# The sum of two gathered operands: in the gather's DMA or in TensorE's transposes (two-layer relational GNN)

## The edit

In the second stage the gather from agg1 goes into xe, as the gather from x does in the first stage, with no adding and without waiting for the stored loop product; it waits for the transposes that last read its slot. TensorE waits for both buffers of a tile and transposes both into the same PSUM bank, the second pair accumulating onto the first: four transposes per tile instead of two.

```diff
             def gather_rows(l, t):
-                if l == 0:
-                    if t >= TE:
-                        pool.wait_ge(e[0]["tr"], t - TE + 1)
-                    pool.indirect_dma_start(out=xe[:, t % TE], out_offset=None, in_=x[:, :],
-                                            in_offset=bass.IndirectOffsetOnAxis(ap=src_i[:, t:t + 1], axis=0)
-                                            ).then_inc(e[0]["row"][t % TE], 16)
-                else:
-                    pool.wait_ge(e[1]["pe"][t % TE], 16 * (t // TE + 1))
-                    pool.indirect_dma_start(out=pe_t[:, t % TE], out_offset=None, in_=agg1[:, :],
-                                            in_offset=bass.IndirectOffsetOnAxis(ap=src_i[:, t:t + 1], axis=0),
-                                            compute_op=ALU.add).then_inc(e[1]["row"][t % TE], 16)
+                el = e[l]
+                if t >= TE:
+                    pool.wait_ge(el["tr"], t - TE + 1)
+                pool.indirect_dma_start(out=xe[:, t % TE], out_offset=None, in_=(x if l == 0 else agg1)[:, :],
+                                        in_offset=bass.IndirectOffsetOnAxis(ap=src_i[:, t:t + 1], axis=0)
+                                        ).then_inc(el["row"][t % TE], 16)
...
                 if l == 0:
                     pe.wait_ge(el["z"], t + 1)
-                    tile = xe[:, s]
+                    tiles = [xe[:, s]]
                 else:
+                    pe.wait_ge(el["pe"][s], 16 * (turn + 1))
                     pe.wait_ge(el["row"][s], 16 * (turn + 1))
-                    tile = pe_t[:, s]
+                    tiles = [pe_t[:, s], xe[:, s]]
                 after(pe, el["lo"], t)
-                for i in range(KH):
-                    last = pe.matmul(psT[0][:, i * P:(i + 1) * P], tile[:, i * P:(i + 1) * P], ident[:],
-                                     start=(i == 0), stop=True, is_transpose=True, skip_group_check=True)
+                for n, tile in enumerate(tiles):
+                    for i in range(KH):
+                        last = pe.matmul(psT[0][:, i * P:(i + 1) * P], tile[:, i * P:(i + 1) * P], ident[:],
+                                         start=(n == 0 and i == 0), stop=(n == len(tiles) - 1), is_transpose=True,
+                                         skip_group_check=True)
                 last.then_inc(el["tr"], 1)
```

## The program it belongs to

```python
h = jnp.maximum(_layernorm(x), 0.0)            # h_init

def _rgcn_layer(h, basis, comp, loop_w, bias, src, dst, etypes, enorm):
    hsrc = h[src]                              # 12,500 x 256
    coef = comp[etypes]                        # 10 coefficients per edge
    msg = jnp.zeros_like(hsrc)
    for b in range(basis.shape[0]):            # 10 bases of 256x256
        msg = msg + coef[:, b:b + 1] * (hsrc @ basis[b])
    msg = msg * enorm
    agg = jax.ops.segment_sum(msg, dst, num_segments=h.shape[0])
    return agg + bias + h @ loop_w

h = relu(_rgcn_layer(h, basis1, comp1, loop_w1, bias1, ...))
h = relu(_rgcn_layer(h, basis2, comp2, loop_w2, bias2, ...))
h = h + h_init
out = x + (layernorm(h) * ln_g + ln_b)
```

## Where the time went without the edit

| | us |
|---|---|
| median of 3 runs | 2397.42 (2393.15 to 2398.67) |
| the profiled execution, its own time | 2393.15 |
| its span | 2391.0 |
| TensorE busy (PE) | 2293.7 (96%) |
| VectorE busy (DVE) | 1933.5 (81%) |
| ScalarE busy (ACT) | 1149.0 (48%) |
| GpSimd busy (POOL) | 1279.4 (54%) |
| products with the bases (L622), each of three groups of 1960 | 776.1 to 797.0 |

### Its profile

The page is one execution under the profiler, slowest core; times in us unless marked ns, Lnnn a source line. Parts: engine busy times, 40 slices in busy tenths (PEclk is TensorE's granted clock), DMA queues, the critical chain, the costliest instruction groups (busy, mean ns, idle before and its releaser), DMA issues.

```text
span 2391.0 us, 50272 instructions
## 1 busy us (share of the span) xinstructions
PE 2293.7 (96%) x13524; PEld 2007.3 (84%) x13524; DVE 1933.5 (81%) x5816; ACT 1149.0 (48%) x2664; POOL 1279.4 (54%) x999
## 2 busy tenths in 40 slices
PE   5999999999999979999999999989999999999996
PEld 4888877888888858888888888879999999999996
DVE  4777777777777767777777777769999999999998
ACT  3333333333333322222222222238888888888886
POOL 3224555444444334444444444436787777777787
PEclk9999999999999989999999999999999999999998
DMA  9996776677533334444444445446777777777784
GB/s 346 410 404 192 215 209 203 208 219 247 153 84 77 72 83 88 88 89 88 88 88 88 89 88 141 88 121 234 263 281 262 265 261 266 259 268 254 271 279 145
DMA packets 187579, 452.65 MB, mean 189 GB/s; under 512 B 23850, under 2 KB 95306, under 8 KB 187462
## 3 DMA queue, kind: packets, MB, share of 16 engines
q1 hardware_dynamic: 134470, 396.21, 47.1%
q0 software_dynamic: 50272, 52.68, 14.5%
q10 hardware_dynamic: 2720, 2.62, 0.3%
HBM read 259.02 MB, written 192.42 MB: 189 GB/s over the span
## 4 chain that ended last, share of the span: by engine, by line
PE 32%; DVE 22%; issue 9%; DVEq 1%; POOL 1%; DMA 0%; ACT 0%; POOLq 0%; ACTq 0%
PE psM L622 29%; DVE cst L1148 6%; DVE dst_row L1126 5%; DVE psM L1117 4%; DVE dst_row L1133 2%; DVE psS L1159 2%; PE psT L572 1%; DVE loA L885 1%; DVE loB L885 1%; DVE cnr L1139 1%; PE psS L585 0%; PE psS L583 0%; PE psM L666 0%; DVE cnr L1142 0%; DVEq L1120 0%
## 5 line engine op out<-in xcount | busy, mean ns | idle before, releaser
L988 DVE SCALAR_TENSOR_TENSOR xg<-psM,cw,xg 128x256 f32<-128x256 f32 x1568 | 684.8, 478 | 338.1 <-PE psM L622 335.6
L622 PE MATMUL psM<-basis_hi,hiA 128*128 128x512 f32 x1960 | 797.0, 407 | 19.9 <-DVE loA L885 19.9
L622 PE MATMUL psM<-basis_hi,loA 128*128 128x512 f32 x1960 | 779.0, 397 | 0.0
L622 PE MATMUL psM<-basis_lo,hiA 128*128 128x512 f32 x1960 | 776.1, 396 | 0.0
L492 POOL DMA_INDIRECT agg<-magg,sidx x156 | 248.5, 1593 | 641.0 <-ACT magg L769 409.1
L622 PEld LDWEIGHTS psM<-basis_hi,loA 128*128 128x128 f32 x1960 | 371.2, 189 | 89.8
L622 PEld LDWEIGHTS psM<-basis_hi,hiA 128*128 128x128 f32 x1960 | 371.0, 189 | 89.0 <-issue 22.8
L622 PEld LDWEIGHTS psM<-basis_lo,hiA 128*128 128x128 f32 x1960 | 372.6, 190 | 67.4
L738 ACT ACTIVATE xg<-psM,cw 128x256 f32<-128x256 f32 x392 | 164.7, 471 | 375.0 <-DVE xg L1098 225.3
L549 POOL TENSOR_TENSOR xg<-dst_row,xg 128x512 f32<-128x512 f32 x196 | 253.4, 1293 | 164.1 <-DVE dst_row L1133 164.0
L666 PE MATMUL psM<-hiA,loop_hi 128*128 128x256 f32 x784 | 239.2, 305 | 19.6 <-issue 19.6
(11 more groups left out here) (100 smaller groups left out, 4283.2 us busy)
## 6 DMA issues: line engine op xcount, KB each, us to landing
xg<-in_x_dram SPq DMA_DIRECT2D x196, 512.0 KB, 5.4
agg<-agg_init SPq DMA_DIRECT2D x194, 512.0 KB
basis_raw<-agg SPq DMA_DIRECT2D x98, 512.0 KB, 6.7
dst_row<-agg SPq DMA_DIRECT2D x98, 512.0 KB, 4.1
out_dram<-xg SPq DMA_DIRECT2D x97, 512.0 KB, 4.8
pre_e<-xg SPq DMA_DIRECT2D x98, 128.0 KB, 3.9
xg<-pre_e SPq DMA_DIRECT2D x98, 128.0 KB, 3.3
dst_row<-in_dst_dram SPq DMA_DIRECT2D x10, 625.0 KB, 11.6
```

Of the source, the lines that this page charges most:

```text
L622: last = pe.matmul(psM[b][:], h[:, k % 2, kh * P:(kh + 1) * P], w[:, kh, b * W2:(b + 1) * W2], start=(n == 0), stop=(n == 3 * KH - 1))
L988: dve.scalar_tensor_tensor(out=acc[:, s, j], in0=psM[b][:, j * D:(j + 1) * D], scalar=cw[:, s, n + 2:n + 3], in1=acc[:, s, j], op0=ALU.mul ...
```

## Timing with the edit

Change in run time: +0.88%.

| | before | after |
|---|---|---|
| median, us | 2398.05 (2393.15 to 2399.12, 4 runs) | 2419.76 (2417.37 to 2420.33, 4 runs) |
| ratio after / before | | 1.0088, 95% interval 1.0074 to 1.0101 |
| span of the profiled execution, us | 2391.0 | 2418.9 |
| TensorE busy, us | 2293.7 | 2316.9 |
| GpSimd busy, us | 1279.4 | 1222.8 |

The medians differ by 21.7 us. The ratio is not their quotient (1.0091): it is taken over more runs, all ten on record of the changed kernel among them, whose median is 2417.83 us. Its interval puts the cost of the change between 18 and 24 us.

A forecast was written before the change was run, and what follows sets the result against it. The prediction took TensorE alone to bound the second layer, so 98 tiles with two more transposes each add 21.6 us and a shorter starting wait saves 0.5: 2397.4 + 21.6 - 0.5 = 2418.5 us, range 2412 to 2424.

The forecast's parts named there:

- What bounds the second layer: Second layer, 861 to about 1590 us: TensorE alone is the chain, without slack, next tile's transposes 7.46 us after the last.
- The size: Second layer: every tile grows by 0.22 us, over 98 tiles 21.6 us; 19.6 to 24.5 with a pair at 0.20 to 0.25.
- The price of one transpose: TensorE, second layer: a pair takes 0.22 us; four in a row, read from the node stage, 0.44, or 0.11 each.
- What was put at next to nothing: Gather's add and wait removed, off the path: the 13.0 us wait at layer start at most about a microsecond shorter.
- The strongest way to the other side: Second layer: extra pair fills TensorE time spent waiting for VectorE, gather trims the start: about 2396 us; faster 0.02, same 0.03.

## Afterwards

### Why the prediction was right

The forecast was 2418.5 us, slower, and 2419.76 was measured. Its steps, one by one:

**What bounds the second layer: right.** The forecast read the stage as a chain of TensorE work without a gap, 7.46 us per tile. The kernel that kept the adding gather and only transposed each tile twice had a period of 7.69 us and took 2422.6 us, ratio 1.0113 (1.0096 to 1.013): what was put on TensorE came out at the end. It came out with some 5 us on top (26.4 us above before, where 98 pairs at 0.22 make 21.6), which the forecast's terms do not explain; in the trace the layer grew by 21.2 us only, and the origin of the rest is open.

**The main cause.** The change makes the kernel slower because the sum that a gather's DMA used to form for nothing is formed by two more transposes per tile on the engine that bounds the stage. In the chain a tile's transposes grow from 0.22 to 0.44 us and the period from 7.46 to 7.69 us. TensorE's clock has no part in it: the granted share in this layer was 0.99 before and 1.00 after. With the new gather and both waits kept, but only one pair transposed (so that the loop product was missing from the messages), the period was 7.46 us again and the kernel took 2398.21 us, ratio 1.0002 (0.9992 to 1.0012).

**The size: right.** 98 tiles at 0.22 us were put at 21.6 us. The medians differ by 21.7 us (2419.76 less 2398.05). That they meet to 0.1 us is partly luck, as the ratio (1.0074 to 1.0101) allows 18 to 24 us. The traces are sharper and give nearly the same, if the stage is taken from the first product behind its first tile to the first node normalization behind its last one (in these lines: start us, us, what):

```profile
861.01 5.46 PE psM L622 x12
...
1598.88 1.08 ACT dst_row L846 x2
```

before, 737.9 us, and after

```profile
865.16 4.99 PE psM L620 x12
...
1624.35 1.08 ACT dst_row L844 x2
```

759.2 us: 21.3 us more, which is 97 tiles (the first tile's transposes stand ahead of that stretch) at 0.22. TensorE is busy in 734.2 of the 737.9 us and in 755.5 of the 759.2. The same stretch is 759.1 us in the kernel that only transposed twice (865.97 to 1625.07) and 738.0 in the one with the new gather and a single pair (868.65 to 1606.65).

**The price of one transpose: right.** The forecast took 0.22 us for a pair from the layer itself. That four in a row are no dearer it took from another stage, where four and a 256-column product filled 0.56 us, 0.11 each. In the second layer four take 0.44. The single record of such a transpose shows 272 ns; 196 more of those would be 53 us, more than twice what was measured. The Trainium skill ("TensorE: Matmul & The Clock Gate", Part 4: PE-mode transpose) gives about 275 ns for one 128x128 transpose inside a kernel, for bf16, and puts most of that down to access latency. The record of 272 ns, here of float32, is close to it. The distance of 110 ns between transposes shows that most of such a record overlaps with the next one when they follow each other: the former is how long one takes, the latter what one more costs.

**What was put at next to nothing: small, with two readings off.** Dropping the add makes the gather 0.58 us shorter on GpSimd (1557 to 978 ns) and its landing 0.7 us sooner (4.0 to 3.3 us in the middle of the layer), yet gathers are issued ahead of their use. The forecast said some three tiles ahead; in the middle of the layer it is two: in the kernel before, the 48th gather starts at 1193.56 us and the 48th tile's transposes at 1209.43, some 16 us or two periods later, against 4.0 us to land:

```profile
1193.56 1.56 POOL L471 DMA_INDIRECT xg<-agg,src_i  x1 [0.30 <-issue]
...
1209.43 0.38 PE L572 MATMUL psT<-ident,xg 128*128 128x128 f32 x2
```

TensorE waited for one only at the start of the layer, in the kernel before and in the changed one alike. In the changed kernel the trace puts that wait so:

```profile
  ACT xg L721: 15.7, 1
  DMA xg<-agg,src_i: 10.9, 1
```

10.9 us instead of 13.0, and 12.9 again in the kernel that kept the adding gather. The forecast allowed "at most about a microsecond" and put 0.5 into its sum; the wait is 2.1 us shorter. The landing of that first gather is half of it. Of the chain of before, then of the chain of after:

```profile
855.32 3.81 DMA xg<-agg,src_i
```

```profile
860.06 2.79 DMA xg<-agg,src_i
```

That is 1.0 us. The other 1.0 lies in the last scatter ahead of it, which held GpSimd for 2.60 us in the kernel before and for 1.55 in the changed one:

```profile
849.72 2.60 POOL L492 DMA_INDIRECT agg<-magg,sidx  x1 [4.85 <-DMA agg<-magg,sidx]
```

```profile
855.46 1.55 POOL L487 DMA_INDIRECT agg<-magg,sidx  x1 [4.78 <-DMA agg<-magg,sidx]
```

The gather is not shown to be its cause: with the plain gather and the two pairs of transposes set apart, that scatter took 2.52 us. All of this falls due once and is too little to be told apart in the times: the kernel with the plain gather and one pair stood at 1.0002 of before.

**The strongest way to the other side** was that TensorE's back-to-back rows hide a dependence on VectorE, so that the extra pair fills time that would be waited anyway. It did not hold: the period grew by 0.23 us (7.46 to 7.69), the whole of what the extra pair takes.

**What the two profiles show beyond it.** Their spans differ by 27.9 us, 6 more than the medians. Of that, 21.3 lie in the second layer; 4.2 lie ahead of the layer's first product (861.01 against 865.16 us) and 2.4 behind the first node normalization. Single executions differ by as much in both places. The kernel that kept the adding gather and transposed twice has the instructions of before up to the end of the first layer, and its last scatter of that layer starts at 854.32 us, against 849.72 in the kernel before; its first product of the second layer starts at 865.97. The part behind the first node normalization, which is the same code in all kernels, takes 792.1 us before, 794.6 in the changed kernel and 793.4 to 793.8 in the three kernels of the experiments. The profiled execution of before, 2393.15 us, is the fastest of its four, and that of the changed kernel, 2421.01 us, the slowest of its ten.

### What to carry to other kernels

An adding gather forms a sum beside the compute engines. Here moving that sum to the engine without slack cost the whole of it (0.22 us in each tile), though the instructions are small, and relieving an engine with slack (57 us of GpSimd) gave nothing back. A short instruction in a dense TensorE stream is priced by the distance between starts in the same kernel, times its count, and not by the duration of its record: 0.11 us against 272 ns here. For a stage that repeats, subtract the periods of two traces: they resolve 0.01 us per tile, where the same instructions ahead of the layer ended 5 us apart in two single profiles.

### What the runs showed of the hardware

- A 128x128 float32 transpose on TensorE costs 0.11 us in a stream (at a granted clock of 0.99 to 1.00), about as much as a 256-column float32r product (0.12 us), though it has half the columns; four in a row and two among products cost the same apiece.
- An indirect gather of 128 rows of 1 KB that adds into its destination held GpSimd for 1557 ns, a plain one for 978 ns, and landed 4.0 instead of 3.3 us after its issue (medians of the middle of the layer).
- The adding gathers also moved the same bytes in more packets. The queue of GpSimd in the kernel before, then in the changed one:

```profile
q0 software_dynamic: 50272, 52.68, 14.5%
```

```profile
q0 software_dynamic: 40864, 52.68, 12.2%
```

9,408 packets fewer, 96 for each of the 98 gathers. The count goes with the add in all five kernels: 50272 in the two that gather with it, 40864 in the three that do not. The Trainium skill ("DMA: Bandwidth & Descriptors", SWDGE vs HWDGE vs iDMA) ties an accumulate within a DMA to the software queue of GpSimd. The adding gather's packets are on that queue here, as the page has it. The plain gather's are too, so what the add itself costs is the difference between the two.
